# The slot pass of a four-layer graph network in 20 blocks of 10 columns instead of 10 blocks of 20

## Chip, cores and metric

The kernel runs on one core of one Trainium2 chip. The metric is device time in microseconds (us), the median of several runs. TensorE (PE in the rows), VectorE (DVE), ScalarE (ACT), GpSimd (POOL) and SyncE (SP) each run their own instruction stream in order and meet at semaphores.

## What is computed

A network of four layers over 50,000 nodes with 64 features and 25,000 edges: attention over edges, pairwise interaction, ten steps of graph propagation followed by a perceptron, and two spline convolutions. Each layer reads `h = max(layernorm(x), 0)` and adds its result to `x`. The part that matters here is the end of the third layer:

```python
    h = _ssgc_propagate(x, row, col, w)
    h = jax.nn.relu(h @ W0 + b0)          # 64 -> 256
    return h @ W1 + b1                    # 256 -> 64
...
x = x + _L2_gnn_ref(...)
h = jnp.maximum(_layernorm(x, axis=-1), 0.0)   # what the fourth layer reads
```

## The kernel before

Nodes that no edge touches get this perceptron while the propagation runs (phase `prop_steps`). Nodes that edges touch have a slot each, 128 partitions by `TC` = 200 columns of 64 features; their sums over ten steps are complete only when the propagation ends, and then `slot_pass` does them. This phase stands alone: the propagation lies ahead of it and the spline convolution behind it, with a block boundary at both ends.

`slot_pass` cuts the 200 columns into `SBLK = TC // SJ` blocks of `SJ` = 20 columns. All loops over blocks are unrolled, and the order of the work on each engine is the order in which the code is written:

- SyncE loads, for each block, the propagated sums `pt` and the old rows `xt` (L2522, L2523), two blocks ahead at the start and then as a buffer comes free. Ahead of block 2 it also starts two large transfers of zeros into the tables of the next phase (L2530).
- VectorE scales a block's sums (`build`, L2568), adds the output bias to `xt` (`bias`, L1783), adds each group's result out of PSUM (`add`, L1790), and when the block is full takes the layernorm: sum (L487), mean (L488), centre (L490), sum of squares (L496), variance (L502), reciprocal (L508), scale (L513). `build(c + 1)` stands behind the scale of block c - 1 and ahead of the bias of block c.
- TensorE works in groups of up to `GROUP` = 4 columns (class `Perceptron`). `tensor_group(c, g)` issues three stages: `turn_rows` (L1683) transposes the columns of group g of block c, `first` (L1697) takes the group **one** back through W0, and `second` (L1708) takes the group **three** back through W1. The turns of a block wait for its `build`; `second` waits until VectorE has added the group before, since there is one PSUM tile `ps_o`.
- ScalarE copies the turned rows (L1764), applies bias and relu (L1741), and for the layernorm of the block before squares (L529) and takes the root (L534). `scalar_block` places the square behind group 2 and the root behind group 3 of the next block.
- GpSimd scatters each finished block to `xh`, one indirect DMA per column (L2511), 198 in all.

With 20 columns a block has five groups of four.

Of the kernel before, what the change touches and what calls it, by code (L numbers as in the profile page):

```python
# [531 lines left out]
def ln_root(act, b, call):  # L532
    act.wait_ge(b["var_made"], call + 1)
    act.activation(b["sd"][:, :], b["var"][:, :], ACT.Sqrt).then_inc(b["sd_made"], 1)  # L534
# [1098 lines left out]
class Perceptron:  # L1633
# [111 lines left out]
    def scalar_block(self, act, c, s):  # L1745
        for g in range(self.groups):
            self.scalar_group(act, c, s, g)
            if not isinstance(c, int) or c > 0:


                if g == 2:
                    self.square(act, c - 1, 1 - s)
                if g == 3:
                    ln_root(act, self.ln, c - 1)

    def scalar_group(self, act, c, s, g):
# [715 lines left out]
            mlp.scale(dve, ch3, MBLK - 1, 1)  # L2472


SJ = 20
SBLK = TC // SJ


def slot_pass(k, a, pr, x2_slots, total, xh, spares):
# [5 lines left out]
    with ExitStack() as st:  # L2485
        k.opened = k.sem("opened", st)
        pt, xt = ([k.sb(f"{n}{s}", [P, SJ, D], F32, st) for s in range(2)] for n in ("pt", "xt"))
        both = [k.sb(f"both{s}", [P, SJ, 2, D], F32, st) for s in range(2)]
        mlp = Perceptron(k, st, SJ, SBLK, pt, xt, [x[:, :, 0, :] for x in both], [x[:, :, 1, :] for x in both])
        G = mlp.groups  # L2490
# [5 lines left out]
        def sent_by(c):  # L2496

            return 16 * sum(1 for b in range(c % 2, c, 2) for t in range(SJ) if b * SJ + t < T + 2)

        @block.gpsimd  # L2500
        def _(pool):
# [3 lines left out]
            for c in range(SBLK):  # L2505
                s = c % 2
                pool.wait_ge(mlp.made, c + 1)
                set_limit()
                for t in range(SJ):
                    if c * SJ + t < T + 2:  # L2510
# [535 lines left out]
```

## Time and profile before

| | us |
|---|---|
| median of 3 runs | 9049.06 |
| lowest, highest | 9043.79, 9054.67 |
| the profiled execution's own time | 9041.97 |
| its span | 9040.3 |
| first build of the slot pass to the end of its last scatter | 7286.69 to 7622.68 |

The profiled execution lies 7.1 us under the median and 1.7 us above its own span. Times in the rows are counted from the start of the span. The slot pass takes 336 us, 3.7% of it.

### The profile page before, as it was taken

To read this page: it belongs to the slowest core of one execution; us is meant where nothing else is said; L and a number is where in the kernel's file an instruction comes from. 1 tells how busy PE (TensorE), PEld (TensorE's weight loads), DVE (VectorE), ACT (ScalarE), POOL (GpSimd) and SP (SyncE) were. 2 spreads that over 40 slices of the span, in tenths; PEclk is the share of its full clock that TensorE was granted. 3 is DMA by queue.
4 is the path that set the end of the run, shared out by engine and by line. 5 is a ranking of instruction groups with operands and counts; after the bars stand their busy time and mean duration, and the time that the engine had idled before them with its cause. 6 is when DMAs were issued, how large, how long until landed. Compare 5 with 4: busy or idle time off the path is not lost. (4 is left out here: it accounts for less than half of the span.)

```text
span 9040.3 us, 63849 instructions
## 1 busy us (share of the span) xinstructions
PE 4016.1 (44%) x17494; PEld 2922.8 (32%) x17494; DVE 3854.0 (43%) x7601; ACT 1100.8 (12%) x1916; POOL 6047.5 (67%) x5708
## 2 busy tenths in 40 slices
PE   4622400221047761070155545555455565892892
PEld 2311200221013320070144444444444454551551
DVE  5632500557646673332222222222222233693793
ACT  0000000211012221102011111111111121210210
POOL 0777776775757756467666666666666646787786
PEclk9666855655555665555555555555555565996996
DMA  0000100110031102302344444444444432423524
GB/s 7 4 12 27 48 6 21 23 22 11 15 85 22 22 15 52 105 18 65 117 125 132 136 127 131 135 133 136 126 132 135 129 136 67 121 17 50 165 17 70
DMA packets 552807, 658.81 MB, mean 73 GB/s; under 512 B 355273, under 2 KB 401203, under 8 KB 548846
## 3 DMA queue, kind: packets, MB, share of 16 engines
q1 hardware_dynamic: 332690, 507.44, 17.3%
q0 software_dynamic: 219936, 149.29, 10.0%
q8 instruction: 73, 1.20, 0.1%
q14 instruction: 108, 0.88, 0.0%
HBM read 376.68 MB, written 322.53 MB: 77 GB/s over the span
## 5 line engine op out<-in xcount | busy, mean ns | idle before, releaser
L2260 POOL DMA_INDIRECT prop_steps_rows<-table,cols_place x1960 | 1902.6, 971 | 923.8 <-issue 629.5
L2351 PE MATMUL prop_steps_ps<-prop_steps_rows,slots_sums 128*128 128x64 f32 x3920 | 865.6, 420 | 1503.6 <-DMA prop_steps_rows<-table,cols_place 1107.1
L2351 PEld LDWEIGHTS prop_steps_ps<-prop_steps_rows,slots_sums 128*128 128x128 f32 x3920 | 841.8, 330 | 1526.2 <-issue 1006.1
L2440 DVE SCALAR_TENSOR_TENSOR prop_steps_ps<-prop_steps_old,cols_keep,prop_steps_ps 128x64 f32<-128x64 f32 x1960 | 389.2, 283 | 1666.6 <-PE prop_steps_ps L2351 1666.6
L2729 POOL DMA_INDIRECT base<-conv_rows_rows_all,spline_to x392 | 654.9, 1671 | 133.7 <-issue 124.7
L193 POOL DMA_INDIRECT rec_src<-sort_rec_stage,sort_rec_idx x392 | 472.5, 1205 | 136.6 <-issue 114.7
L193 POOL DMA_INDIRECT rec_dst<-sort_rec_stage,sort_rec_idx x392 | 427.7, 1091 | 136.5 <-issue 114.7
L227 POOL DMA_INDIRECT att_rows_rows<-in_x_dram,att_rows_idx x392 | 430.4, 1098 | 132.1 <-issue 120.7
L2795 PE MATMUL conv_rows_ps_m<-conv_rows_w,conv_rows_zt 128*128 128x320 f32 x1568 | 475.1, 447 | 46.9 <-DVE conv_rows_prod L2937 45.0
L1483 POOL DMA_INDIRECT pair_rows_rows<-x,pair_rows_idx x392 | 405.9, 1035 | 126.5 <-issue 115.2
L2382 ACT ACTIVATE prop_steps_new<-prop_steps_ps 128x896 f32<-128x896 f32 x140 | 128.4, 917 | 2267.7 <-DVE prop_steps_tot L2445 2267.7
L368 PE MATMUL sort_ps_x<-sort_hot,all_identb 128*128 x1568 | 313.8, 309 | 127.7 <-DVE sort_prod L330 125.5
L330 DVE SCALAR_TENSOR_TENSOR sort_prod<-sort_hot,sort_ps_x 128x256 f32<-128x256 f32 x784 | 308.4, 420 | 135.0 <-PE sort_ps_x L368 124.2
L1708 PEld LDWEIGHTS prop_steps_ps_o<-prop_steps_w,prop_steps_hidden 128*128 128x128 f32 x1600 | 326.8, 311 | 64.4 <-issue 64.4
L1708 PE MATMUL prop_steps_ps_o<-prop_steps_w,prop_steps_hidden 128*128 128x64 f32 x1600 | 344.8, 405 | 1.2 <-DVE prop_steps_both L1790 1.2
L2795 PEld LDWEIGHTS conv_rows_ps_m<-conv_rows_w,conv_rows_zt 128*128 128x128 f32 x1568 | 288.5, 194 | 165.3 <-ACT conv_rows_zt L2852 43.2
L2511 POOL DMA_INDIRECT xh<-slot_pass_both,cols_to x198 | 206.2, 1041 | 196.2 <-DVE slot_pass_both L513 138.0
L1453 POOL DMA_INDIRECT x<-pair_weights_stage,pair_weights_send_idx x196 | 215.5, 1100 | 145.6 <-DVE pair_weights_stage L1424 78.6
L1998 POOL DMA_INDIRECT cols_place<-place_of,sums_other x196 | 185.2, 945 | 190.1 <-DVE sums_key L2046 127.7
L1229 PE MATMUL pair_rows_ps_i<-pairs_basis,pair_rows_ut 64*128 64x512 f32 x392 | 304.7, 918 | 5.4 <-DVE pair_rows_prod L1296 5.4
L193 POOL DMA_INDIRECT x<-att_sums_stage,att_sums_idx x196 | 250.6, 1279 | 82.9 <-issue 57.3
L2018 PE MATMUL sums_ps_k<-all_ident,sums_key 128*128 128x128 f32 x392 | 100.3, 438 | 406.8 <-DVE sums_key L2046 406.8
(500 smaller groups left out, 8641.8 us busy)
## 6 DMA issues: line engine op xcount, KB each, us to landing
prop_steps_old<-table SPq DMA_DIRECT2D x140, 448.0 KB, 4.6
prop_steps_tot<-total SPq DMA_DIRECT2D x140, 448.0 KB, 3.9
table<-prop_steps_new SPq DMA_DIRECT2D x140, 448.0 KB, 2.5
total<-prop_steps_tot SPq DMA_DIRECT2D x140, 448.0 KB, 3.1
prop_steps_rows<-table,cols_place POOLq DMA_INDIRECT x1960
table<-slots_yt SPq DMA_DIRECT2D x32, 781.2 KB
xh<-prop_steps_both SPq DMA_DIRECT2D x20, 1250.0 KB
base<-conv_rows_yt SPq DMA_DIRECT2D x130, 192.0 KB, 3.6
```

Of the source, the lines that this page charges most:

```text
L193: pool.indirect_dma_start(table, bass.IndirectOffsetOnAxis(ap=idx_stage[s][:, t:t + 1], axis=0), stages[s][:, t, :], None, bounds_check=li ...
L227: pool.indirect_dma_start(stages[s][:, t, g, :], None, table, bass.IndirectOffsetOnAxis(ap=idx_stage[s][:, g, t:t + 1], axis=0), bounds_ch ...
L330: dve.scalar_tensor_tensor(out=prod[:, h, :], in0=hot[:, bass.ds(i * 14 + j, 1), :].rearrange("p o d -> p (o d)"), scalar=1.0, in1=ps_x[h] ...
L368: last = pe.matmul(ps_x[h][:, 0:DIG], k.identb[:, :], hot[:, bass.ds(i * 14 + (j + q), 1), :].rearrange("p o d -> p (o d)"), start=False, ...
L1229: pe.matmul(ps_i[j][:, :], ut[:, ring, j * P:(j + 1) * P], w.basis[:, :], start=True, stop=True).then_inc(i_made, 1)
L1483: pool.indirect_dma_start(stages[s][:, t, g, :], None, gather, bass.IndirectOffsetOnAxis(ap=idx_stage[s][:, g, t:t + 1], axis=0), bounds_c ...
L1708: last = pe.matmul(self.ps_o[:, q * D:(q + 1) * D], self.hidden[:, ring, h, q % 2, q // 2 * P:(q // 2 + 1) * P], self.w1[:, h, :], start=h ...
L2260: pool.indirect_dma_start(gb[s][:, t, :], None, tables[q], bass.IndirectOffsetOnAxis(ap=pr.place[:, at:at + 1], axis=0), bounds_check=None ...
L2351: last = pe.matmul(ps[s][:, t * D:(t + 1) * D], sums[:, c * CH + t, :], gb[s][:, t, :], start=True, stop=True)
L2440: last = dve.scalar_tensor_tensor(out=cell, in0=old[s][:, t, :], scalar=pr.keep[:, c * CH + t:c * CH + t + 1], in1=cell, op0=ALU.mult, op1 ...
L2729: pool.indirect_dma_start(base, bass.IndirectOffsetOnAxis(ap=spline.to[:, t:t + 1], axis=0), rows_all[:, t, :], None, bounds_check=None, o ...
L2795: pe.matmul(to[e], zt[:, ring, (2 * e + q) * P:(2 * e + q + 1) * P], w[:, q, :], start=q == 0, stop=False)
```

## The change

The blocks become 10 columns wide, 20 of them, and each has three groups, of four, four and two columns. With three groups there is no group 3, so ScalarE's square and root both stand behind group 2 of the next block. The propagation's perceptron keeps its five groups, and its code comes out as before.

```diff
-                if g == 2:
+                if g == min(2, self.groups - 1):
                     self.square(act, c - 1, 1 - s)
-                if g == 3:
+                if g == min(3, self.groups - 1):
                     ln_root(act, self.ln, c - 1)
...
-SJ = 20
+SJ = 10
 SBLK = TC // SJ
```

On TensorE, in the middle of the slot pass, a block was five rounds before, each with a turn (`ps_t`), a `first` (`ps_u`) and a `second` (`ps_o`); one round and the start of the next:

```order
L1683 MATMUL slot_pass_ps_t<-all_ident,slot_pass_pt 128x128 x2
L1697 MATMUL slot_pass_ps_u<-slot_pass_turned_p,slot_pass_w 128x256 x4
L1708 MATMUL slot_pass_ps_o<-slot_pass_w,slot_pass_hidden 128x64 x8
L1683 MATMUL slot_pass_ps_t<-all_ident,slot_pass_pt 128x128 x2
L1697 MATMUL slot_pass_ps_u<-slot_pass_turned_p,slot_pass_w 128x256 x4
```

Now, on TensorE at the same place, three rounds make a block. The last row triple of one block and the first triple of the next:

```order
L1683 MATMUL slot_pass_ps_t<-all_ident,slot_pass_pt 128x128
L1697 MATMUL slot_pass_ps_u<-slot_pass_turned_p,slot_pass_w 128x256 x4
L1708 MATMUL slot_pass_ps_o<-slot_pass_w,slot_pass_hidden 128x64 x4
L1683 MATMUL slot_pass_ps_t<-all_ident,slot_pass_pt 128x128 x2
L1697 MATMUL slot_pass_ps_u<-slot_pass_turned_p,slot_pass_w 128x128 x4
L1708 MATMUL slot_pass_ps_o<-slot_pass_w,slot_pass_hidden 128x64 x8
```

What moved: the `second` that completes block c - 1 (x4, the two-column group) is issued by `tensor_group(c, 2)`, the last round of block c, and the next instruction is the first turn of block c + 1. Before, the last `second` of block c - 1 was issued in `tensor_group(c, 2)` too, but two more rounds of block c's own turns followed it.

On VectorE, one block of the slot pass before, from its layernorm to the adds of the next:

```order
L487 TENSOR_REDUCE slot_pass_mln_sum<-slot_pass_both 128x20
L488 TENSOR_SCALAR slot_pass_mln_mean<-slot_pass_mln_sum 128x20
L490 TENSOR_TENSOR slot_pass_both<-slot_pass_both,slot_pass_mln_mean 128x20x64
L496 TENSOR_REDUCE slot_pass_mln_ssq<-slot_pass_mln_sq 128x20
L502 TENSOR_SCALAR slot_pass_mln_var<-slot_pass_mln_ssq 128x20
L508 RECIPROCAL slot_pass_mln_rstd<-slot_pass_mln_sd 128x20
L513 SCALAR_TENSOR_TENSOR slot_pass_both<-slot_pass_both,slot_pass_mln_rstd 128x20x64
L2568 TENSOR_TENSOR slot_pass_pt<-slot_pass_pt,cols_share 128x1280
L1783 TENSOR_TENSOR slot_pass_xt<-slot_pass_xt,slot_pass_b 128x1280
L1790 TENSOR_TENSOR slot_pass_both<-slot_pass_ps_o,slot_pass_xt 128x4x64 x5
```

And now, on VectorE at the same place:

```order
L487 TENSOR_REDUCE slot_pass_mln_sum<-slot_pass_both 128x10
L488 TENSOR_SCALAR slot_pass_mln_mean<-slot_pass_mln_sum 128x10
L490 TENSOR_TENSOR slot_pass_both<-slot_pass_both,slot_pass_mln_mean 128x10x64
L496 TENSOR_REDUCE slot_pass_mln_ssq<-slot_pass_mln_sq 128x10
L502 TENSOR_SCALAR slot_pass_mln_var<-slot_pass_mln_ssq 128x10
L508 RECIPROCAL slot_pass_mln_rstd<-slot_pass_mln_sd 128x10
L513 SCALAR_TENSOR_TENSOR slot_pass_both<-slot_pass_both,slot_pass_mln_rstd 128x10x64
L2568 TENSOR_TENSOR slot_pass_pt<-slot_pass_pt,cols_share 128x640
L1783 TENSOR_TENSOR slot_pass_xt<-slot_pass_xt,slot_pass_b 128x640
L1790 TENSOR_TENSOR slot_pass_both<-slot_pass_ps_o,slot_pass_xt 128x4x64 x2
L1790 TENSOR_TENSOR slot_pass_both<-slot_pass_ps_o,slot_pass_xt 128x2x64
```

The order is the same; each sequence carries half the columns and comes 20 times instead of ten.

## Rows read from the trace of the kernel before

**Rows 1.** Timeline of VectorE, one block's layernorm: start, duration, work, wait ahead

```profile
7344.80 0.42 DVE L1790 TENSOR_TENSOR slot_pass_both<-slot_pass_ps_o,slot_pass_xt 128x256 f32<-128x256 f32 x1 [2.79 <-PE slot_pass_ps_o L1708]
7345.26 1.49 DVE L487 TENSOR_REDUCE slot_pass_mln_sum<-slot_pass_both 128x20 f32<-128x1280 f32 x1
7346.99 1.49 DVE L490 TENSOR_TENSOR slot_pass_both<-slot_pass_both,slot_pass_mln_mean 128x1280 f32<-128x1280 f32 x1
7349.81 1.49 DVE L496 TENSOR_REDUCE slot_pass_mln_ssq<-slot_pass_mln_sq 128x20 f32<-128x1280 f32 x1 [1.33 <-ACT slot_pass_mln_sq L529]
...
7352.10 1.49 DVE L513 SCALAR_TENSOR_TENSOR slot_pass_both<-slot_pass_both,slot_pass_mln_rstd 128x1280 f32<-128x1280 f32 x1
7353.51 1.48 DVE L2568 TENSOR_TENSOR slot_pass_pt<-slot_pass_pt,cols_share 128x1280 f32<-128x1280 f32 x1
7354.91 1.48 DVE L1783 TENSOR_TENSOR slot_pass_xt<-slot_pass_xt,slot_pass_b 128x1280 f32<-128x1280 f32 x1
7356.43 0.42 DVE L1790 TENSOR_TENSOR slot_pass_both<-slot_pass_ps_o,slot_pass_xt 128x256 f32<-128x256 f32 x1
```

**Rows 2.** Timeline of TensorE after such a layernorm, same columns

```profile
7391.52 3.64 PE L1708 MATMUL slot_pass_ps_o<-slot_pass_w,slot_pass_hidden 128*128 128x64 f32 x16 [4.28 <-DVE slot_pass_both L1790]
7394.96 0.63 PE L1683 MATMUL slot_pass_ps_t<-all_ident,slot_pass_pt 128*128 128x128 f32 x2
7395.52 2.08 PE L1697 MATMUL slot_pass_ps_u<-slot_pass_turned_p,slot_pass_w 64*128 64x256 f32 x8
7397.53 2.03 PE L1708 MATMUL slot_pass_ps_o<-slot_pass_w,slot_pass_hidden 128*128 128x64 f32 x16
7399.40 0.39 PE L1683 MATMUL slot_pass_ps_t<-all_ident,slot_pass_pt 128*128 128x128 f32 x2
7399.71 1.13 PE L1697 MATMUL slot_pass_ps_u<-slot_pass_turned_p,slot_pass_w 64*128 64x256 f32 x8
7400.78 2.00 PE L1708 MATMUL slot_pass_ps_o<-slot_pass_w,slot_pass_hidden 128*128 128x64 f32 x16
7402.61 0.39 PE L1683 MATMUL slot_pass_ps_t<-all_ident,slot_pass_pt 128*128 128x128 f32 x2
```

**Rows 3.** Busy time of each engine by block, with TensorE's granted clock (PEclk)

```profile
core 0: us, PE busy (x) PEld busy (x) DVE busy (x) ACT busy (x) POOL busy (x), PEclk, DMA share, GB/s
7318.00:7352.00 34.00, 22.63 (x130) 18.31 (x130) 10.26 (x14) 9.03 (x17) 20.72 (x20) 0.65 0.37 129
7352.00:7387.00 35.00, 30.18 (x132) 24.43 (x130) 11.96 (x16) 9.09 (x18) 20.06 (x20) 0.50 0.20 67
7387.00:7414.00 27.00, 20.23 (x132) 16.11 (x130) 11.79 (x15) 9.06 (x17) 19.63 (x19) 0.75 0.24 83
...
7540.00:7567.00 27.00, 20.74 (x136) 16.25 (x132) 11.79 (x15) 9.24 (x18) 19.12 (x18) 0.82 0.10 34
7567.00:7599.00 32.00, 16.66 (x74) 15.13 (x72) 11.36 (x14) 4.02 (x6) 24.02 (x22) 0.50 0.11 38
```

**Rows 4.** Groups of VectorE and ScalarE of nearby sizes: busy us, mean ns

```profile
L2937 DVE TENSOR_TENSOR conv_rows_prod<-conv_rows_ps_m,spline_knots 128x640 f32<-128x640 f32 x196 | 161.6, 824 | 20.8 <-PE conv_rows_ps_m L2800 14.3 <-DVE conv_max_prev L593 0.2
L529 ACT ACTIVATE slot_pass_mln_sq<-slot_pass_both 128x1280 f32<-128x1280 f32 x10 | 12.7, 1269 | 32.7 <-DVE slot_pass_both L490 32.7
L529 ACT ACTIVATE prop_init_ln_sq<-prop_init_xc 128x896 f32<-128x896 f32 x14 | 13.3, 949 | 251.3 <-DVE prop_init_xc L490 251.3
```

**Rows 5.** DMA issues of the slot pass: KB each, median us to landing

```profile
base<-slot_pass_zeros SPq DMA_DIRECT2D x2, 6304.0 KB, 27.0
slot_pass_pt<-total SPq DMA_DIRECT2D x10, 640.0 KB, 4.2
slot_pass_xt<-x_slots SPq DMA_DIRECT2D x10, 640.0 KB, 5.5
```

**Rows 6.** Timeline of block 2's load and build, and of the pass's end

```profile
7286.69 1.34 SPq L2530 DMA_DIRECT2D base<-slot_pass_zeros  x2
...
7309.93 0.34 SPq L2522 DMA_DIRECT2D slot_pass_pt<-total  x1
...
7323.98 1.49 DVE L2568 TENSOR_TENSOR slot_pass_pt<-slot_pass_pt,cols_share 128x1280 f32<-128x1280 f32 x1 [5.75 <-DMA slot_pass_pt<-total]
...
7597.76 1.49 DVE L513 SCALAR_TENSOR_TENSOR slot_pass_both<-slot_pass_both,slot_pass_mln_rstd 128x1280 f32<-128x1280 f32 x1
...
7600.02 0.97 POOL L2511 DMA_INDIRECT xh<-slot_pass_both,cols_to  x1 [2.50 <-DVE slot_pass_both L513]
...
7621.71 0.97 POOL L2511 DMA_INDIRECT xh<-slot_pass_both,cols_to  x1 [0.31 <-issue]
```

## The prediction

> **What bounds the kernel now.** I read the slot pass as a stage by itself, since block boundaries close it off on both sides. It runs from the first build at 7286.69 to the end of the last scatter at 7621.71 + 0.97 = 7622.68 [rows 6]. Nothing outside it changes, so the whole effect is how far that end moves.
>
> First the timeline of VectorE, to see what a block costs beside its matmuls. From the last add of one block (7344.80) to the first add of the next (7356.43) VectorE does only the layernorm, the next build and the bias [rows 1]. That is 11.63 us for 20 columns. No add is made in that time, so TensorE can finish one more `second` at most. Then the timeline of TensorE: it comes out of such a stretch after 4.28 us without work, and then goes round by round [rows 2]. A round takes two very different times. In the first one the pieces start 3.44 (second, 7391.52 to 7394.96), 0.56 (turn) and 2.01 us (first) apart, 6.01 together. From 7399.40 on they take 0.31, 1.07 and 1.83, 3.21 together. That factor of almost two is the granted clock. The busy table by block shows it: PEclk is 0.50, which is 1.2 GHz throughout, in blocks that take 34 to 35 us, and 0.75 to 0.82 in those that take 27 [rows 3]. The view has nine blocks after the first: four at 0.50, two at 0.65 to 0.67, three at 0.75 to 0.82. GpSimd is busy 19 to 24 us in each and mostly waits for the scale.
>
> So a block is a loop through two engines: five rounds of TensorE, of which one or so is hidden behind the layernorm, and one VectorE sequence. TensorE is the larger part.
>
> **The change, part by part.**
>
> *The VectorE sequence gets shorter, but not by half.* From the sum to the build it takes 7353.51 - 7345.26 = 8.25 us [rows 1]. Four VectorE passes over 1280 elements and one ScalarE square lie in it. A VectorE pass over 640 elements takes 0.82 us in a row of another phase, the square 0.74 us by the line through its 896 and 1280 rows [rows 4]. The five passes lose 4 x (1.49 - 0.82) + (1.27 - 0.74) = 3.2 us; mean, variance, root and reciprocal keep theirs. That leaves 5.05 us. It comes 20 times instead of ten, so VectorE's own work per 20 columns rises by some 1.9 us.
>
> *TensorE loses the round that hid behind it.* This is the term that decides. Before, once the last `second` of block c - 1 was issued in round 2 of block c, rounds 3 and 4 of the same block followed. Their turns were already built, so TensorE did the next `second` and most of another round while VectorE normalised. Now round 2 is the last of block c. The next instruction is the turn of block c + 1. It waits for `build(c + 1)`, which VectorE reaches only behind the scale of block c - 1. Queued behind that turn on TensorE stands the `second` that the next add needs, although all its own inputs are there. ScalarE's relu and copy for it wait too, and then VectorE's add. Both halves of the loop therefore run one after the other.
>
> The period of a 10-column block at the low clock, from build to build:
>
> - build and its signal: 0.82 + 0.15 = 0.97. The 0.15 is the step from the end of an add to the matmul behind it, at 7356.85 as at 7391.37 [rows 1, 2].
> - turn 0.56, `first` of the two-column group, `second` 3.44. That `first` streams half the columns (128 for 256) in as many instructions. It lies between half of 2.01 and all of it; I take 1.3, nearer to half. Together 5.30.
> - a full round, 6.01.
> - half a turn 0.28, a full `first` 2.01, half a `second` 1.72 and 0.2 of drain (3.64 against 3.44): 4.21.
> - the small add to the sum, 0.37, and the sequence of 5.05.
>
> Together **21.9 us**. With the same steps at the high clock, 0.97 + 2.89 + 3.21 + 2.35 + 0.37 + 5.05 = 14.8 us.
>
> *The clock.* In each block TensorE now sits still for 0.37 + 5.05 + 0.97 = 6.4 us. Before, it sat still for 4.28 us and was at the low clock when it resumed [rows 2]. I expect a low start in every block. In the block of rows 2 the clock rose 6 us after the resumption; by PEclk two more blocks rose about as early, two rose halfway, four never. A burst now lasts 15.5 us. A rise after 6 us would save some 4.5 us of it, one after 12 us some 1.7. With the old shares that is (3 x 4.5 + 2 x 1.7) / 9 = 1.9 us, T = 20.0. But the first round of each burst is thinner than before (half a `first`), so I take 1.4: **T = 20.5 us**, with 20.0 and 21.9 as the near ends.
>
> The Trainium skill, in "TensorE: Matmul & The Clock Gate", section "Loop structure matters more than you think", says that a wait ahead of each burst of matmuls makes the burst run cold. By that rule alone T would be 21.9, a rival below. The trace agrees in how such a burst starts (0.50), not always in how it goes on.
>
> *Loads.* SyncE may load block c + 2 when block c's adds are done, at the start of the sum. `pt` lands after 4.2 us as 640 KB [rows 5], and build needs half of that 5.05 us later. Hidden, with 0.85 us to spare; if the cover were gone, each microsecond late costs 18. `xt` goes out 0.4 us later and lands after 5.5, for a bias at 5.8; 0.1 us late at most, and `second` takes longer anyway. The 20 more DMA issues on SyncE cost nothing, since it only waits there.
>
> *Start.* Block 2's load before went out at 7309.93 and landed at 7323.98, behind the zeros started at 7286.69 [rows 6], which take 27.0 us to land [rows 5], to 7314 or 7315. With three adds instead of five it goes out some 8 us earlier, still behind the zeros. It can't be there before 7315 and is there by 7324; I take 7321. So blocks 0 and 1 win almost nothing by being small.
>
> *GpSimd and the end.* Ten scatters at 0.97 + 0.31 = 1.28 us are 12.8 us [rows 6], less than T, so GpSimd waits for each block. At the end it had 18 scatters left, 7600.02 to 7622.68, 1.26 us each. Now eight are left: 10.1 us, **12.6 less**. The last block, with nothing left to turn, takes 0.82 + 0.42 + 3.79 + 0.42 + 2.07 + 0.33 + 5.12 = 13.0 us from bias to the end of the scale. Then come 0.77 (7599.25 to 7600.02) and 10.1.
>
> *The sum.* Build 2 at 7321, 18 periods, 13.0 + 0.8 + 10.1: the end is at 7344.9 + 18 T. With T = 20.5 that is 7713.9, against 7622.7: **+91 us**. On the profiled execution's 9041.97 this gives 9133. That execution lies 7.1 us under the median of the runs, so for a median I forecast 9140.
>
> **The rivals.** (a) *As forecast*, T from 18 to 21.5: +46 to +109, 9095 to 9158. 75 in 100.
>
> (b) *No burst ever reaches the high clock.* For: the idle time before each burst is longer than before and the burst shorter. Against: five of nine did rise. T = 21.9, end at 7739.1, +116, 9165. With late loads some us more. 15 in 100.
>
> (c) *TensorE still hides a round*, because I misread which instruction waits. Then 5.3 us fall off T = 20.5: +0 to +33 by how much of it; the order of instructions speaks against it. 4 in 100, near 9070.
>
> (d) *The clock holds.* If 6.4 us of rest did not lower it, T = 14.8; the last block takes 10.6, and the end is 7321 + 267 + 10.6 + 10.9 = 7610, 13 us **earlier**: 9036, within what can't be told from no change. The shorter tail and the shorter layernorm decide from T = 15.4 downward. For it speaks only that bursts of 0.75 exist; against it, that every stretch of a layernorm in the nine blocks was followed by a low start. With GpSimd near its own 12.8 per block it can't go far below. 6 in 100, of which a third is really faster.
>
> **How the numbers follow.** The forecast is (a). About 0.2%, 18 us, is what a measurement of this kernel can tell from no change. Slower by more: (a), (b) and (c) without its lowest part, 93. Within: 5. Faster: 2. The range of 8 in 10 runs from T = 18 (+46) to T = 21.9 with 10 us for loads and the start (+126): 9095 to 9175.
>
> **What would show it.** Right: scales some 20 to 22 us apart; a wait of the turn (L1683) for the build (L2568) in nearly every block, 18 times 5 to 6 us, where before there was one; waits of `second` for the add gone; PEclk over the pass nearer 0.5 than the mean before; builds never waiting for loads after block 2; the last scatter about 11 us behind the last scale. Wrong: scales 15 us apart, a turn that starts before the build ahead of it is done, builds that wait for `pt`, or a change in the time of any other phase.

## The result, and the profile after

The changed kernel is slower by about 1%.

| | before | after |
|---|---|---|
| median of 5 runs, us | 9054.67 | 9159.04 |
| lowest, highest | 9043.79, 9082.22 | 9144.01, 9175.02 |
| ratio after/before, 95% interval | | 1.0111, 1.0092 to 1.0130 |
| span of the profiled execution | 9040.3 | 9142.3 |
| slot pass, first build to the end of the last scatter | 335.99 | 445.95 |

The forecast was 9140 with a range of 9095 to 9175. The pass grew by 110.0 us. The span grew by 102.0 only, because the pass began 6.6 us earlier (first build 7280.09 for 7286.69 [rows 6]) and what lies behind it took 1416.3 for 1417.6. In the twelve traces of this case the first build stands anywhere between 7280.09 and 7334.01, and 29 runs of the kernel before spread from 9047.57 to 9095.02. So from here on the length of the pass in the trace is the sharper measure, and the medians stand beside it. Each kernel was traced once.

**VectorE.** The timeline of the changed kernel over one block's layernorm (start, duration, work, and in brackets the wait ahead of it), the stretch of [rows 1]:

```profile
7337.17 0.82 DVE L513 SCALAR_TENSOR_TENSOR slot_pass_both<-slot_pass_both,slot_pass_mln_rstd 128x640 f32<-128x640 f32 x1
...
7354.43 0.29 DVE L1790 TENSOR_TENSOR slot_pass_both<-slot_pass_ps_o,slot_pass_xt 128x128 f32<-128x128 f32 x1 [3.69 <-PE slot_pass_ps_o L1708]
7354.76 0.82 DVE L487 TENSOR_REDUCE slot_pass_mln_sum<-slot_pass_both 128x10 f32<-128x640 f32 x1
...
7357.45 0.82 DVE L496 TENSOR_REDUCE slot_pass_mln_ssq<-slot_pass_mln_sq 128x10 f32<-128x640 f32 x1 [0.80 <-ACT slot_pass_mln_sq L529]
...
7359.00 0.82 DVE L513 SCALAR_TENSOR_TENSOR slot_pass_both<-slot_pass_both,slot_pass_mln_rstd 128x640 f32<-128x640 f32 x1
7359.74 0.82 DVE L2568 TENSOR_TENSOR slot_pass_pt<-slot_pass_pt,cols_share 128x640 f32<-128x640 f32 x1
```

From the sum to the build it is 7359.74 - 7354.76 = 4.98 us; before it was 8.25. From scale to scale it is 7359.00 - 7337.17 = 21.83 us for ten columns. Between the scales of blocks 1 and 18 lie 17 periods; 15 are 21.82 to 21.84, the other two 18.17 and 18.28.

**TensorE.** The timeline of the same block, same columns, beside [rows 2]:

```profile
7338.78 0.69 PE L1683 MATMUL slot_pass_ps_t<-all_ident,slot_pass_pt 128*128 128x128 f32 x2 [6.22 <-DVE slot_pass_pt L2568]
7339.40 1.23 PE L1697 MATMUL slot_pass_ps_u<-slot_pass_turned_p,slot_pass_w 64*128 64x128 f32 x8
7340.56 3.67 PE L1708 MATMUL slot_pass_ps_o<-slot_pass_w,slot_pass_hidden 128*128 128x64 f32 x16
7344.03 0.63 PE L1683 MATMUL slot_pass_ps_t<-all_ident,slot_pass_pt 128*128 128x128 f32 x2
7344.59 2.08 PE L1697 MATMUL slot_pass_ps_u<-slot_pass_turned_p,slot_pass_w 64*128 64x256 f32 x8
7346.60 3.67 PE L1708 MATMUL slot_pass_ps_o<-slot_pass_w,slot_pass_hidden 128*128 128x64 f32 x16
7350.07 0.42 PE L1683 MATMUL slot_pass_ps_t<-all_ident,slot_pass_pt 128*128 128x128 f32 x1
7350.42 2.08 PE L1697 MATMUL slot_pass_ps_u<-slot_pass_turned_p,slot_pass_w 64*128 64x256 f32 x8
7352.43 1.97 PE L1708 MATMUL slot_pass_ps_o<-slot_pass_w,slot_pass_hidden 128*128 128x64 f32 x8
7360.62 0.69 PE L1683 MATMUL slot_pass_ps_t<-all_ident,slot_pass_pt 128*128 128x128 f32 x2 [6.22 <-DVE slot_pass_pt L2568]
```

TensorE works without a gap from 7338.78 to 7354.4, then rests 6.22 us until the build. It rests once per block, and the whole rest is the layernorm. The `first` behind the first turn (7339.40) is that of the two-column group, 1.16 us to the next piece.

**The waits**, view of both kernels over the pass (columns: total us, times, longest). Before:

```profile
PE slot_pass_ps_o L1708 <- DVE slot_pass_both L1790: 51.9, 11, 11.6
PE slot_pass_ps_t L1683 <- DVE slot_pass_pt L2568: 35.9, 1, 35.9
```

After:

```profile
POOL xh L2511 <- DVE slot_pass_both L513: 251.9, 19, 92.3
PE slot_pass_ps_t L1683 <- DVE slot_pass_pt L2568: 152.9, 19, 32.5
DVE slot_pass_mln_ssq L496 <- ACT slot_pass_mln_sq L529: 16.0, 20, 0.8
DVE slot_pass_pt L2568 <- DMA slot_pass_pt<-total: 8.3, 1, 8.3
PE slot_pass_ps_o L1708 <- DVE slot_pass_both L1790: 2.6, 2, 2.0
```

The turn now waits for the build 19 times. The first time is the start of the pass; the other 18 make 120.4 us. The wait of `second` for the add has gone. A build waits for its load once, for block 2.

**The clock**, busy table by block, beside [rows 3]:

```profile
core 0: us, PE busy (x) PEld busy (x) DVE busy (x) ACT busy (x) POOL busy (x), PEclk, DMA share, GB/s
7338.00:7360.00 22.00, 15.61 (x69) 12.67 (x69) 6.63 (x13) 5.13 (x11) 10.28 (x10) 0.50 0.16 53
...
7403.00:7422.00 19.00, 11.95 (x69) 9.68 (x69) 7.30 (x14) 5.13 (x11) 10.30 (x10) 0.68 0.20 63
```

The first row is the usual block, all of it at 1.2 GHz. The second is one of two blocks in which the clock rose on the way. Over the pass the high clock was granted for 13.7 us; before it was 88.7.

**Loads**, the view of DMA issues beside [rows 5]:

```profile
base<-slot_pass_zeros SPq DMA_DIRECT2D x2, 6304.0 KB, 26.8
slot_pass_pt<-total SPq DMA_DIRECT2D x20, 320.0 KB, 3.0
slot_pass_xt<-x_slots SPq DMA_DIRECT2D x20, 320.0 KB, 3.4
```

**The end**, timeline beside [rows 6]:

```profile
7701.82 0.82 DVE L1783 TENSOR_TENSOR slot_pass_xt<-slot_pass_xt,slot_pass_b 128x640 f32<-128x640 f32 x1
7714.15 0.83 DVE L513 SCALAR_TENSOR_TENSOR slot_pass_both<-slot_pass_both,slot_pass_mln_rstd 128x640 f32<-128x640 f32 x1
7725.06 0.97 POOL L2511 DMA_INDIRECT xh<-slot_pass_both,cols_to  x1 [0.31 <-issue]
```

The last block takes 13.16 us from bias to the end of the scale, and the last scatter ends 11.06 us later, for 23.4 before.

**Where the 110 us lie.** The scale that ends the first 20 columns is done 57.9 us after the first build, before 31.5: +26.4. Block 2's build waits for its load behind the zeros, and block 1's last sums wait for block 2. That load went out late too: block 0 ran at 0.50 throughout, a round each 6.0 us, where before it ran mostly at the high clock (PEclk 0.85 from 7286 to 7320). So with three adds in place of five its load still went out only 0.6 us earlier after the first build (22.6 for 23.2):

```profile
7302.70 0.34 SPq L2522 DMA_DIRECT2D slot_pass_pt<-total  x1
```

From there to the end of the last scale it is 377.0 us for 281.0: +96.0. At the low clock throughout, the same stretch would be 17 x 21.83 + 13.07 = 384.2 after. Before it would be 8 x 34.52 for low-clock blocks and 30.73 for the last block, which ran at 0.50: 306.9. That is +77.3 for the lost cover. The other 18.7 are the high clock that was there before (25.9 saved) and is nearly gone (7.2 saved). The shorter tail gives back 12.4. The split by clock is an estimate from these periods.

### The profile page after: what moved, and what is told of

Same layout as the page of the kernel before. It is cut to its first block and busy times, and to the rows that moved or that the text cites. A ratio compares the mean times of both kernels' runs of the same rounds, so it can differ in the third digit from the quotient of the medians.

```text
span 9142.3 us, 64269 instructions
## 1 busy us (share of the span) xinstructions
PE 3969.6 (43%) x17574; PEld 2875.4 (31%) x17574; DVE 3867.9 (42%) x7701; ACT 1111.7 (12%) x1966; POOL 6036.3 (66%) x5708
## 5 line engine op out<-in xcount | busy, mean ns | idle before, releaser
L1483 POOL DMA_INDIRECT pair_rows_rows<-x,pair_rows_idx x392 | 425.1, 1084 | 126.5 <-issue 115.2
L1453 POOL DMA_INDIRECT x<-pair_weights_stage,pair_weights_send_idx x196 | 196.6, 1003 | 145.6 <-DVE pair_weights_stage L1424 77.0
L2718 POOL DMA_INDIRECT conv_rows_rows_all<-xh,spline_odd_row x196 | 203.9, 1040 | 85.3 <-issue 59.4
```

The source lines that it names most:

```text
L1483: pool.indirect_dma_start(stages[s][:, t, g, :], None, gather, bass.IndirectOffsetOnAxis(ap=idx_stage[s][:, g, t:t + 1], axis=0), bounds_c ...
L2718: pool.indirect_dma_start(rows_all[:, t, :], None, rows, bass.IndirectOffsetOnAxis(ap=row_of[:, t:t + 1], axis=0), bounds_check=None, oob_ ...
```

## The experiments

Theory: TensorE and VectorE run one after the other, because the last sums of block c - 1 are issued in the last round of block c, right ahead of a turn that waits for `build(c + 1)`; and with a rest in each block the high clock is seldom granted. Rivals: that only the clock is at fault; that the cost comes with the number of blocks (more small VectorE work, more loads) and not with the order. The ratios are to runs of the kernel before that were timed beside each group: median 9054.67 for the change, 9073.23 for experiments 1, 2, 4 and 5, 9071.51 for 3, 7 and 8 and the first of 6, 9068.03 for 9 and the second of 6.

| run | pass, us | period of scales | high clock, us | median, us | ratio to before (95%) |
|---|---|---|---|---|---|
| before | 336.0 | 31.2 mean, 20 columns | 88.7 | | |
| after | 445.9 | 21.83 | 13.7 | 9159.04 | 1.0111 (1.0092 to 1.0130) |
| build early | 340.9 | 15.35 | 20.5 | 9068.44 | 0.9993 (0.9981 to 1.0005) |
| lag two | 369.9 | 17.14 | 13.7 | 9095.58 | 1.0024 (1.0007 to 1.0041) |
| kept warm | 347.1 | 15.42 | 286.7 | 9072.36 | 1.0001 (0.9991 to 1.0011) |
| wide, early | 346.7 | 31.6 at low clock | 51.2 | 9092.13 | 1.0015 (1.0001 to 1.0030) |
| groups of two | 407.6 | 19.12 | 0.0 | 9134.88, one run | |
| zeros last | 429.8 | 21.83 | 27.3 | 9146.93, one run | |
| early, zeros last | 314.6 | 15.35, 11.85, 17.2 | 75.1 | 9036.13 | 0.9967 (0.9952 to 0.9982) |
| early, warm, zeros last | 301.1 | 13.3 to 14.1 | 256.0 | 9011.91 | 0.9943 (0.9923 to 0.9963) |
| wide, early, warm | 344.7 | 30.8 to 32.05 | 194.6 | 9073.56 | 1.0003 (0.9993 to 1.0014) |
| wide, zeros last | 341.5 | as before | 75.1 | 9062.73 | 0.9993 (0.9982 to 1.0004) |

Against these medians every version but "wide, early" comes out 3 to 25 us better than the length of its pass says. For the two fastest the pass is 21 and 35 us shorter than the 336.0 of before, and the kernel 35 and 60 us faster. One reading is that the single trace of the kernel before has an unusually short pass; no run shows it.

**1. The build moved ahead of the last add.** `build(c + 2)` stands ahead of the last add of block c, so the next turns are ready before the layernorm begins. SyncE loads `pt` before the adds are over; its wait for them now stands between the loads of `pt` and `xt`.

```diff
-                sp.wait_ge(mlp.x3_made, (c - 1) * G)
...
+                if c > 1:
+                    sp.wait_ge(mlp.x3_made, (c - 1) * G)
...
+            build(1)
...
-                if c + 1 < SBLK:
-                    build(c + 1)
...
+                    if g == G - 1 and c + 2 < SBLK:
+                        build(c + 2)
                     mlp.add(dve, c, g, s)
```

> Ten-column blocks as in the change, but the build of block c + 2 stands ahead of the last add of block c (and its sums are loaded as soon as the turns of block c are done, apart from the rows xt), so the turn of the next block finds its input ready when the layernorm starts. Theory (the lost cover: TensorE waits at the turn for a build that stands behind the layernorm): the wait of the turn for the build, 153 us in the change, all but vanishes; TensorE works through the layernorm, and the period at the low clock falls from 21.8 to its own work of 15.5 us, the slot pass from 446 to 310 to 340 us, the kernel to some 9030 to 9060. Rival (small blocks cost it: more and shorter instructions, fixed parts paid 20 times): the period stays over 20 us and the pass over 420 us, since every instruction is still there in the same number.

The period is 15.35 us. In the waits only the turns of the first two blocks are left:

```profile
PE slot_pass_ps_t L1683 <- DVE slot_pass_pt L2569: 53.8, 2, 32.6
```

TensorE's timeline across a block boundary of this kernel:

```profile
7412.31 0.42 PE L1683 MATMUL slot_pass_ps_t<-all_ident,slot_pass_pt 128*128 128x128 f32 x1
...
7414.67 1.97 PE L1708 MATMUL slot_pass_ps_o<-slot_pass_w,slot_pass_hidden 128*128 128x64 f32 x8
7416.43 0.64 PE L1683 MATMUL slot_pass_ps_t<-all_ident,slot_pass_pt 128*128 128x128 f32 x2
```

The turn at 7416.43 follows the `second` with no gap, where the changed kernel rested 6.22 us. With as many blocks, loads and small operations as the changed kernel, this one can't be told from the one before. It is the order that costs 21.83 - 15.35 = 6.5 us per block. The pass (340.9) and the median (9068) came out just above their forecasts of 310 to 340 and 9030 to 9060. The pass could be shorter still: block 0 waited 22.1 us in its last add, because the build of block 2 now stands ahead of it and its sums lie behind the zeros.

**2. `second` two groups back in place of three.** The sums of block c - 1 are then complete one round earlier, and the last round of block c runs during the layernorm.

```diff
-        for stage, lag in ((self.first, 1), (self.second, 3)):
+        for stage, lag in ((self.first, 1), (self.second, self.LAG)):
...
+        mlp.LAG = 2
```

> Ten-column blocks, build where the change has it, but the second matmul stage of the slot pass lags two groups behind the turns instead of three, so that one round of the same block is again left for TensorE behind the last add. Theory (lost cover): a round is again done during the layernorm; period at the low clock 16.4 us, slot pass 335 to 355 us, kernel 9050 to 9070. Rival (fixed parts of small blocks): period over 20 us. A second rival: with a lag of two the relu of ScalarE comes too late for the second stage and TensorE waits for it in every round, some 1.5 to 2.5 us each: period 20 to 22 us, with waits on the hidden tile in the trace that the change does not have.

The cover came back: the turns still wait 19 times, but 17 of these waits are 1.53 us in place of 6.22. The other two are the start (32.5) and block 2 (22.1), whose load lies behind the zeros.

```profile
PE slot_pass_ps_t L1684 <- DVE slot_pass_pt L2570: 80.7, 19, 32.5
DVE slot_pass_mln_ssq L496 <- ACT slot_pass_mln_sq L529: 36.7, 20, 1.9
```

The size was off, 17.14 for 16.4 and 370 for 335 to 355. The second row is enough for the miss in the period: the sum of squares waits 36.7 us for ScalarE's square, in the changed kernel 16.0, so 1.0 us more per block. ScalarE now has a round's relu to do during the layernorm (7405.86 to 7407.01 in its timeline), and the square stands behind it. The second rival fell: TensorE doesn't wait for the relu in the middle of the pass.

**3. Groups of two columns.** Five groups per block of ten, so three-back `second` again ends two rounds before the block does.

```diff
+class SmallGroups(Perceptron):
+    GROUP = 2
...
-        mlp = Perceptron(k, st, SJ, SBLK, pt, xt, [x[:, :, 0, :] for x in both], [x[:, :, 1, :] for x in both])
+        mlp = SmallGroups(k, st, SJ, SBLK, pt, xt, [x[:, :, 0, :] for x in both], [x[:, :, 1, :] for x in both])
```

> Ten-column blocks of the change, but in five groups of two columns in the slot pass instead of three groups of four, four and two; everything else as in the change. With five groups and a lag of three, two rounds of the same block again stand behind the last add. Theory (the number of rounds left behind the last add decides, not the width of the block): TensorE no longer waits for the build at the turn, period at the low clock 18.7 us (more turns and first-stage matmuls than in three groups, but covered), slot pass 370 to 400 us. Rival (small pieces cost it): period 22 us or more, pass over 446 us, since this version has the most and the smallest instructions of all.

```profile
PE slot_pass_ps_o L1708 <- DVE slot_pass_both L1790: 62.0, 21, 12.2
PE slot_pass_ps_t L1683 <- DVE slot_pass_pt L2572: 32.8, 1, 32.8
```

These waits have the pattern of the kernel before: no turn waits for a build after the first, and `second` waits for the add about once a block. The period is 19.12 us, with the clock never up. With experiments 1 and 2 that is three ways of giving TensorE work during the layernorm, and each takes off time. This one is worth 2.7 us per block, less than the others; why was not taken apart beyond the add waits of 2.7 to 3.0 us, which each block still has. The pass missed its upper bound of 400 by 8.

**4. The rest filled with work.** After the last `second` ahead of a waiting turn, TensorE does 32 matmuls of the identity into a spare PSUM tile that nothing reads. The order of everything else is that of the changed kernel.

```diff
+        ps_spare = k.pb("ps_spare", [P, 512], F32, st)
...
+                if c > 1:
+                    for _ in range(32):
+                        pe.matmul(ps_spare[:, 0:P], k.ident[:, :], k.ident[:, :], start=True, stop=True)
```

> The change, with 32 matmuls of two constant tiles into a spare PSUM tile ahead of TensorE's wait for each build from block 2 on; their result is used by nothing. They fill the 6.2 us in which TensorE stood still. Theory (the low clock is due to that rest): the granted clock is at its high level in nearly the whole slot pass, the period is 14.8 us instead of 21.8, the slot pass 320 to 335 us, the kernel 9030 to 9060 us. Rival (the clock is low in this stage for another reason, or the filling delays the turn): the clock stays at half, filling takes up to 10 us of each period and the period grows to 24 us and more, the slot pass over 480 us.

The busy table over the middle of the pass (same columns as above) and the filling of one block on TensorE:

```profile
7330.00:7620.00 290.00, 283.52 (x2360) 258.09 (x2359) 120.36 (x221) 92.82 (x199) 188.71 (x177) 0.96 0.23 71
```

```profile
7404.69 7.36 PE L2549 MATMUL slot_pass_ps_spare<-all_ident 128*128 128x128 f32 x64
7411.89 0.38 PE L1683 MATMUL slot_pass_ps_t<-all_ident,slot_pass_pt 128*128 128x128 f32 x2
```

The clock is up nearly throughout and the period falls from 21.83 to 15.42 us, though nothing was taken off the path. The forecast was 14.8: the filling ends at 7411.89, 0.9 us after the build (7411.02), so it is itself on the path for that long. The pass missed its 320 to 335 as well, with 347.1. By this run the clock alone is worth as much as the lost cover, 6.4 and 6.5 us per block. It doesn't show that the clock caused the slowdown: the kernel before had the high clock for only 88.7 us. Nor does it show that the rest alone kept the clock low: experiment 1 has no rest, and its clock was up for only 20.5 us.

**5. Wide blocks with the early build.** Blocks of 20 columns as before, `build(c + 2)` ahead of the last add of block c, and the bias of the next block ahead of its last add but one. The loads are those of experiment 1.

```diff
-SJ = 10
+SJ = 20
...
+                    if g == G - 2 and c + 1 < SBLK:
+                        bias(c + 1)
+                    if g == G - 1 and c + 2 < SBLK:
+                        build(c + 2)
```

> Twenty-column blocks as before the change, with the build of block c + 2 ahead of the last add and the bias of block c + 1 ahead of the add before it, so that neither stands between the layernorm and the next add. Theory: the stretch from last add to first add falls from 11.6 to 8.8 us, so each of nine blocks loses 2.8 us, and TensorE rests 1.5 instead of 4.3 us; the slot pass falls from 336 to 311 us or less, and if the shorter rest lets the clock stay high longer, to 290. Rival: the clock decides alone and moves at random, no difference beyond 10 us.

A block at the low clock falls from 34.5 to 31.6 us, as forecast. Two narrow blocks of experiment 1 take 30.7, so at the low clock small blocks cost nothing in themselves once both have the early build. The pass did not get shorter (346.7). VectorE's timeline in block 0:

```profile
7370.81 1.49 DVE L2569 TENSOR_TENSOR slot_pass_pt<-slot_pass_pt,cols_share 128x1280 f32<-128x1280 f32 x1 [15.91 <-DMA slot_pass_pt<-total]
```

The build of block 2 waits 15.91 us for sums that lie behind the zeros, and the adds of block 0 queue behind it on VectorE. I had left that out of the forecast of 311 at most.

**6. The zeros behind the loads.** SyncE starts the two transfers of zeros after its last load; nothing in the pass reads them.

```diff
+            for c in range(2, SBLK):
+
+                sp.wait_ge(mlp.turned, (c - 1) * G)
+                sp.wait_ge(mlp.x3_made, (c - 1) * G)
+                load(c)
             sp.wait_ge(zeroed, 1)
             for table in spares:
...
-            for c in range(2, SBLK):
-
-                sp.wait_ge(mlp.turned, (c - 1) * G)
-                sp.wait_ge(mlp.x3_made, (c - 1) * G)
-                load(c)
```

In the changed kernel:

> The change, with the two transfers of zeros for the next phase issued behind the last load of the slot pass instead of ahead of block 2's. Theory of the start: block 2's sums no longer queue behind the zeros, so its build comes 26 to 27 us after the first build instead of 36; the periods stay at 21.8 us; slot pass 436 us instead of 446. Rival: the loads were not what build 2 waited for, or the zeros now delay the end of the phase: pass 446 us, or the spline phase starts more than 12 us behind the last scatter.

In the kernel before:

> The kernel before the change with nothing but the zeros behind the last load. Theory: block 2's sums no longer queue behind the zeros; its build follows the first scale at once, 31 to 32 us after the first build instead of 37.3, and the slot pass takes 328 to 332 us by that, plus or minus some 15 for where the clock rises. Rival: nothing changes beyond the clock.

VectorE's timeline of the first run, first build and build of block 2:

```profile
7298.66 1.56 DVE L2568 TENSOR_TENSOR slot_pass_pt<-slot_pass_pt,cols_share 128x640 f32<-128x640 f32 x2 [6.03 <-DMA slot_pass_b<-in_L_gnn_b_dram]
...
7319.25 0.82 DVE L2568 TENSOR_TENSOR slot_pass_pt<-slot_pass_pt,cols_share 128x640 f32<-128x640 f32 x1
```

Block 2 is built 20.6 us after the first build and no longer waits, where it was 36.0; the pass is 16.1 shorter. The forecast had 26 to 27. Block 0 rose to the high clock here, with rounds of some 3.2 us, and its scale came 19.9 us after the first build, for 26.8. So of the 15.4 us 6.9 are the clock's and 8.5 the zeros', which fits the wait of 8.3 that is gone. With wide blocks the build came 32.6 us after the first, for 37.3, close to the 31 to 32 of the forecast. The pass was 341.5 for the forecast 328 to 332: the scale of block 1 ends no earlier than before (67.1 us after the first build, 67.0 before), as block 0 was slower, and the clock was up for 75.1 us in place of 88.7. The last block took 33.79 us for 30.73: its first add waited 5.2 us for 2.1 before, while the zeros moved beside it. So for the wide kernel nothing is shown to be won beyond the earlier build.

**7. Early build and zeros last, narrow blocks.** The edits of 1 and 6 together.

> The kernel with the early build (first experiment) and the zeros behind the last load. Build early made block 0 wait for block 2's sums too, which lay behind the zeros: its first scale came 40.9 us after the first build. Theory: that falls to some 27 us and the later periods stay at 15.35, so the slot pass is 341 - 14 = 327 us against 336 before the change; the whole kernel 0.1% faster than before, hardly to be told. Rival: other transfers delay the loads and the pass stays at 340.

```profile
7320.00:7560.00 240.00, 212.01 (x1142) 174.48 (x1140) 107.29 (x198) 82.10 (x179) 161.67 (x163) 0.62 0.25 83
```

The pass is 314.6 us, 12 below the forecast. Three parts make it up. The first scale came 19.6 us after the first build, for 27: without the wait for block 2's load (22.1 in experiment 1) the start gains 21 us, not 14. The clock gave some 12.5 over the next 17 periods: in this execution it rose in every third block (periods 15.35, 11.85 and 17.2), in experiment 1 with the same steady code almost never. And the zeros took 6.4 back: they now run beside the last blocks, and the period of block 18 is 21.73 us. This is the first version faster than both kernels.

**8. The same with filling.** Experiment 7 and 20 filling matmuls per block from block 1 on.

> As the run before it, with 20 constant matmuls into a spare PSUM tile ahead of each block's turns from block 1 on, 4.5 us a block at the high clock (0.225 us each, as the filling of the third experiment took). Theory: what raises the clock is how dense TensorE's work is, not that it never rests; the clock goes to its high level and stays, TensorE needs 8.3 + 4.5 = 12.8 us a block and GpSimd 12.8 to 13.4 us, so the period is 13.0 to 13.6 us, the slot pass 285 to 300 us, the kernel 0.4 to 0.5% faster than before the change. Rival: the clock stays low as in the first experiment, the filling adds 9 us to each block: period 24 us, pass over 450 us.

Busy table, the waits and TensorE's filling of this kernel:

```profile
7320.00:7560.00 240.00, 226.59 (x1936) 202.48 (x1935) 120.98 (x213) 90.89 (x196) 180.90 (x172) 1.00 0.29 96
```

```profile
DVE slot_pass_both L1790 <- DMA xh<-slot_pass_both,cols_to: 43.4, 17, 7.4
```

```profile
7400.39 4.68 PE L2550 MATMUL slot_pass_ps_spare<-all_ident 128*128 128x128 f32 x40
```

PEclk is 1.00. The pass is 301.1 us, one more than the forecast's upper end, and the kernel is the fastest of all, 9011.91 us, 0.9943 of before (0.9923 to 0.9963). The wait in the middle fence is new: the adds wait for the scatters of the block before last. GpSimd, at 13.3 to 14.1 us per block, has become the one that sets the pace: between the first scatter and 7560 it waits for a scale only 3.4 us in all.

The longest of these waits, 7.4 us where the others are some 2.2, comes while the zeros move at their new place:

```profile
7551.35 1.34 SPq L2537 DMA_DIRECT2D base<-slot_pass_zeros  x2
...
7564.38 0.42 DVE L1790 TENSOR_TENSOR slot_pass_both<-slot_pass_ps_o,slot_pass_xt 128x256 f32<-128x256 f32 x1 [7.37 <-DMA xh<-slot_pass_both,cols_to]
```

The first add of block 18 waits for the scatters of block 16, and the clock, at 1.00 until then, falls to 0.50. That period is 21.88 us, some 8 more than the others. Without it the pass would by this estimate be 293 us, within its forecast. The same place is slow in experiments 7 and 9 and in the wide part of 6, each time with the zeros beside it.

**9. Wide blocks, early build, filling and zeros last.**

> Twenty-column blocks with build and bias early as in the fourth experiment, the zeros behind the last load and 32 constant matmuls (7.2 us at the high clock) ahead of each block's turns from block 1 on. It asks whether narrow blocks are worth anything once TensorE is covered and its clock held. Theory: GpSimd then sets the pace of both (1.28 us a scatter, 25.6 to 27 us for twenty), so the passes differ only by the tail, 18 scatters against 8: slot pass 301 + 12.7 less what the start gives, 300 to 315 us. Rival: narrow blocks also lose in the middle by their 20 fixed sequences, and this one is at 290 us or less.

TensorE's timeline of one block:

```profile
7395.83 1.52 PE L1697 MATMUL slot_pass_ps_u<-slot_pass_turned_p,slot_pass_w 64*128 64x256 f32 x8 [1.90 <-ACT slot_pass_turned_p L1764]
...
7399.81 3.65 PE L1708 MATMUL slot_pass_ps_o<-slot_pass_w,slot_pass_hidden 128*128 128x64 f32 x16 [2.45 <-DVE slot_pass_both L1790]
...
7403.25 9.01 PE L2550 MATMUL slot_pass_ps_spare<-all_ident 128*128 128x128 f32 x64
```

It missed by 30 us, and the rows say why. The filling stands ahead of the block's turns, but with wide blocks TensorE's rest is elsewhere, where it waits 1.90 and 2.45 us. There the clock falls, `second` runs in 3.65, and 9.01 us of filling are paid in full. So this run doesn't compare wide with narrow at the high clock; filling placed in the wide block's rest was not tried.

## Why the prediction was right, and where its size was off

- **The round that is lost: right.** 18 waits of the turn for the build, 6.22 us in all but one, for the 6.4 worked out (the last paragraph had put 5 to 6); `second` no longer waits. Experiments 1, 2 and 3 restored cover in three ways and each shortened the period.
- **The period at the low clock: right.** 21.9 from rows of before, 21.83 measured. The parts: layernorm to build 5.05 and 4.98, the burst 15.5 and 15.6, the two-column `first` 1.3 and 1.16.
- **The clock: mis-sized.** T was taken as 21.9 less 1.4 = 20.5. The 18 periods from block 2's build to the last block's bias took 7701.82 - 7316.07 = 385.75, 21.43 each: the clock gave 0.4 per block, not 1.4. The whole step comes to 16.8 us too little. I gave the old shares of early and late rises too much weight, in bursts that are shorter and follow a longer rest. On the length of the pass the outcome (+110) is nearer to rival (b), +116 with no burst warm, than to the +91 of the forecast; two bursts in 18 rose, so it is neither quite. The forecast tied the low clock to the rest of 6.4 us. A low start did follow every rest, but experiment 1 took the rest away and the clock stayed low, so the rest isn't the whole reason. The Trainium skill ("TensorE: Matmul & The Clock Gate", section "Loop structure matters more than you think") has a long wait between matmuls make them run cold; in 16 of 18 blocks the trace agrees (PEclk 0.50), and the forecast made less of it than it deserved.
- **The start: right to 2 us, in part by luck.** Block 2 was built 36.0 us after the first build, 34.3 forecast, after 8.3 us of waiting behind the zeros. In experiment 6 that wait is gone, so the reason given holds. But the load was to go out some 8 us earlier and went out 0.6 us earlier, since block 0 never reached the high clock that it had before. The forecast had left the clock of block 0 out, and the zeros covered for most of it.
- **Loads and end: right.** No build waits for a load after block 2. The last block took 13.16 for 13.0, the tail 11.06 for 10.9.
- **The sum.** 16.8 from the periods, 1.7 from the start and 0.3 from the end are the 18.8 by which the pass outgrew the forecast of 427.2. Not foreseen: the pass starts 6.6 us earlier. Its first load is issued 3.8 us earlier in this execution, and 2.8 come from the smaller loads, behind which the weights arrive sooner: from the first load's issue to the first build it is 7.58 us for 10.37. With 1.3 us less behind the pass, 91 + 18.8 - 6.6 - 1.3 = 101.9, the 102.0 of the span.
- **The rivals.** (c) fell: no turn starts ahead of its build. (d) didn't occur, but its sum held: with the clock held up in experiment 4 the period was 15.42 for its 14.8, and the kernel's median equalled the one before (ratio 1.0001), as it said for about 15.4, though the pass in its trace is 11 us longer.

Open: what decides the clock of a burst, and with it why block 0 was at the high clock before and at the low one after, and why experiment 1 had the high clock for 20.5 us and experiment 7 for 75.1 with the same steady code.

## What to carry over

When a pipeline runs a stage n groups behind and a wait stands at each block's start, count the groups per block: with no more than n, the last work of one block is queued right ahead of the wait, and the engines take turns. Making blocks smaller crosses that line without any operation changing; moving what the wait asks for ahead of the long sequence on the other engine (here one build ahead of one add) takes the whole cost per block away (experiment 1). Before an instruction is moved forward on an engine, look at what its data is queued behind, for everything after it then waits as well.

## What the runs showed of the hardware

- **Work without a gap did not bring the high clock by itself.** Experiment 1, busy table in the middle of the pass:

```profile
7375.00:7483.00 108.00, 108.00 (x487) 88.72 (x487) 45.76 (x86) 35.48 (x78) 68.01 (x70) 0.50 0.23 76
```

  By this table TensorE is busy for 108.00 of 108.00 us and granted 0.50 throughout. With the filling matmuls in the program it was 0.96 and 1.00 (experiments 4 and 8). The Trainium skill ("TensorE: Matmul & The Clock Gate", section "Why this matters for your kernels") advises keeping TensorE continuously busy for the high clock. In experiments 4 and 8 the filled stretches went that way; in this stretch it didn't, and the measurement decides.
- **The high clock is not the same from one run to another.** Executions of the same steady code had it for 20.5 and for 75.1 us. A forecast should carry both clocks as ends of its range.
- **A small transfer lands late when large ones started ahead of it are still moving.** Block 2's build waited 8.3 us for a load of 320 KB that takes 3.0 us in the median, with 2 x 6304 KB of zeros started ahead of it from the same engine, and 15.91 us in experiment 5; with the zeros behind the loads it didn't wait at all. Then GpSimd's scatters, which another engine starts, were late instead: the add waited 7.37 us for them in experiment 8, for the usual 2.2. So the order on SyncE's queue alone is not the whole cause. The busy table has the DMA engines near full while the zeros move (share 0.96 from 7286 to 7320 before).
